# Narrow-head attention of two layers in row tiles of 32 partitions, with transposed scores and the values stationary

**Profile.** How to read it: one execution, slowest core, us unless ns; L and a number is a source line. 1 busy time by engine, 2 the same in 40 slices (tenths; PEclk the granted TensorE clock), 3 DMA queues, 4 the chain that set the end, 5 groups by cost and what they waited for, 6 DMA issues and landing times.

```text
span 1776.9 us, 21720 instructions
## 1 busy us (share of the span) xinstructions
PE 1396.5 (79%) x7028; PEld 1068.9 (60%) x7032; DVE 1187.1 (67%) x2672; ACT 591.7 (33%) x1743; POOL 365.0 (21%) x276
## 2 busy tenths in 40 slices
PE   3378873888738887388878999998969687786998
PEld 2245652456524565245657888886756566575887
DVE  6775557756577565775647777778576665756776
ACT  1234432344323443234432222221515142431322
POOL 1020010200102001020034544532020110205441
PEclk9799986899868998689988999997889788887999
DMA  9200000000000000000035111110000000000110
GB/s 317 97 7 1 1 1 0 6 0 0 1 0 6 0 0 1 0 0 0 0 113 132 44 53 44 44 53 1 1 6 0 6 0 6 0 0 27 45 35 24
DMA packets 59358, 47.65 MB, mean 27 GB/s; under 512 B 6896, under 2 KB 56464, under 8 KB 58672
## 3 DMA queue, kind: packets, MB, share of 16 engines
q1 hardware_dynamic: 59312, 47.16, 8.9%
HBM read 46.09 MB, written 1.05 MB: 27 GB/s over the span
## 4 chain that ended last, share of the span: by engine, by line
PE 57%; DVE 20%; issue 17%; ACT 3%; POOL 1%; DMA 0%; DVEq 0%; SPq 0%; POOLq 0%
PE bank L673 47%; PE bank L842 5%; DVE pairs L1326 2%; PE bank L991 2%; PE bank L827 1%; ACT pairs L1057 1%; POOL pairs L615 1%; DVE pairs L1545 1%; DVE pairs L1332 1%; DVE pairs L1320 1%; DVE pairs L1319 1%; ACT pairs L1245 1%; PE bank L698 1%; DVE pairs L1482 1%; DVE pairs L1557 1%
## 5 line engine op out<-in xcount | busy, mean ns | idle before, releaser
L673 PE MATMUL bank<-parts 128*128 128x512 f32 (+1 forms) x2400 | 427.5, 341 | 19.3 <-DVE arena L1671 13.3
L673 PEld LDWEIGHTS bank<-parts 128*128 128x128 f32 x2400 | 375.5, 193 | 71.2 <-DVE arena L1671 14.2
L673 PE MATMUL bank<-pairs 128*128 128x128 f32 (+3 forms) x1600 | 333.2, 349 | 17.6 <-ACT pairs L1057 11.9
L1057 ACT ACTIVATE pairs<-bank 128x512 f32<-128x512 f32 (+4 forms) x264 | 137.5, 538 | 521.5 <-PE bank L673 171.9
L615 POOL TENSOR_TENSOR pairs<-pairs,neg_half 128x1 f32<-128x1 f32 x104 | 62.2, 598 | 1098.7 <-DVE pairs L1327 1098.7
L673 PEld LDWEIGHTS bank<-pairs 128*128 128x128 f32 x1600 | 225.6, 204 | 85.4 <-issue 68.6
L673 PE MATMUL bank<-arena,pairs 128*128 128x512 f32 (+3 forms) x636 | 229.3, 513 | 18.9 <-ACT pairs L1057 9.8
L673 PEld LDWEIGHTS bank<-arena,pairs 128*128 128x128 f32 (+1 forms) x640 | 115.8, 187 | 112.2 <-issue 76.8
L1703 DVE SCALAR_TENSOR_TENSOR x_sb<-bank,arena,x_sb 128x256 f32<-128x256 f32 x400 | 165.8, 476 | 21.0 <-PE bank L673 19.6
L842 PE MATMUL bank<-arena,pairs 128*128 128x256 f32 x512 | 119.9, 382 | 20.1 <-ACT pairs L1057 20.1
L583 POOL TENSOR_TENSOR parts<-arena,ones 128x768 fp32r<-128x768 f32 x50 | 93.5, 1869 | 199.5 <-PE bank L673 192.2
(11 more groups left out here) (157 smaller groups left out, 1736.6 us busy)
## 6 DMA issues: line engine op xcount, KB each, us to landing
arena<-L_ffn_weg SPq DMA_DIRECT2D x32, 128.0 KB, 2.1
arena<-L_ffn_weu SPq DMA_DIRECT2D x32, 128.0 KB, 2.3
arena<-L_ffn_wed SPq DMA_DIRECT2D x32, 128.0 KB, 2.3
arena<-L_ffn_W SPq DMA_DIRECT2D x2, 1024.0 KB, 6.0
arena<-ctx SPq DMA_DIRECT2D x16, 128.0 KB, 2.2
arena<-L_xattn_Wq SPq DMA_DIRECT2D x1, 2048.0 KB, 13.8
arena<-L_xattn_Wo SPq DMA_DIRECT2D x1, 2048.0 KB, 17.5
arena<-L_ffn_wq SPq DMA_DIRECT2D x1, 2048.0 KB, 11.0
```

The source lines that it names most:

```text
L673: ins = pe.matmul(o, l, r, start=(k == 0), stop=(k == len(pairs) - 1))
L1057: return act.activation(o, src, ACT.Copy, scale=scale)
```

**Timings so far.**

| | before |
|---|---|
| device time, median of 3 runs | 1778.82 us (1777.81 to 1783.08) |
| the profiled execution | 1778.84 us, span 1776.9 us |
| TensorE (PE) busy | 1396.5 us, 79% of the span |
| TensorE weight loads (PEld) | 1068.9 us, 60% |
| VectorE (DVE) | 1187.1 us, 67% |
| ScalarE (ACT) | 591.7 us, 33% |
| GpSimd (POOL) | 365.0 us, 21% |
| chain that ended last | PE 57%, DVE 20%, issue 17%, ACT 3%, POOL 1% |
| mean granted TensorE clock | 0.884 of full speed |

**Task.**

```python
def _L0_xattn_ref(...):            # NH = 16 heads of HD = 16; T = S = 128 per sequence
    ...
    scores = jnp.einsum('bhsd,bhtd->bhst', q, k) / scale
    scores = jnp.clip(scores, -50.0, 50.0)
    ...
    scores = jnp.where(attend, scores, -10000.0)
    scores = jnp.clip(scores, -50.0, 50.0)
    probs = jax.nn.softmax(scores, axis=-1)
    ...
    ctx = jnp.einsum('bhst,bhtd->bhsd', probs, v)
    ...
    delta = _nan_clean(ctx @ Wo.T + bo)
    ...
def _L2_xattn_ref(q, k, v, Wq, Wk, Wv, Wfc, bfc):   # HEADS = 32, GROUPS = 8, HEAD_DIM = 8
    ...
    kh = jnp.repeat(kh, GROUP_HEADS, axis=1)
    vh = jnp.repeat(vh, GROUP_HEADS, axis=1)
    score = jnp.einsum('bhqd,bhkd->bhqk', qh, kh) / math.sqrt(HEAD_DIM)
    attn = jax.nn.softmax(score, axis=-1)
    out = jnp.einsum('bhqk,bhkd->bhqd', attn, vh)
    out = out.transpose(0, 2, 1, 3).reshape(N, S_, EMBED)
    return out @ Wfc.T + bfc
...
def reference(x, ctx_2048, ...):   # x: (8, 128, 256) f32
    x = x + _L0_xattn_ref(_layernorm(x, axis=-1), ctx_2048, ...)
    x = x + _L0_ffn_ref(_layernorm(x, axis=-1), ...)
    x = x + _L1_xattn_ref(_layernorm(x, axis=-1), ctx_2048, ...)
    x = x + _L1_ffn_ref(_layernorm(x, axis=-1), ...)      # attention and 32 experts
    x = x + _L2_xattn_ref(_layernorm(x, axis=-1), ctx_2048, ctx_2048, ...)
    x = x + _L2_ffn_ref(_layernorm(x, axis=-1), ...)
    x = x + _L3_xattn_ref(_layernorm(x, axis=-1), ctx_2048, ...)
    x = x + _L3_ffn_ref(_layernorm(x, axis=-1), ...)      # 16 experts
    return x
```

**Modification.**

- Layer 0: the queries are written into only two versions per block of 32 partitions (the other head of the pair zeroed by the column qsel). Each score product contracts over 32 partitions (`rows`), eight products of 256 columns for each sequence, four of them on four different blocks of partitions and into four banks. ScalarE takes the exponential straight from PSUM, and VectorE then clips the exponentials to exp(-50) and exp(50). The values become the stationary operand (17 columns) and the exponentials the moving one (128 columns). The result has queries along its columns, so it is copied out by ScalarE and turned back by four transposes.
- Layer 2: the queries of the four heads of each group are padded to blocks of 32 partitions by padded weights (wqp2, wkp2, filled once by GpSimd). A first pass of sixteen products of 256 columns over 32 partitions gives scores from which VectorE takes the negated maxima. They are transposed and added to the query tile as extra rows of the contraction, whose partners in the keys are ones (ksel). A second pass of eight products of 512 columns gives transposed, shifted scores; ScalarE takes eight exponentials of 512 columns from PSUM; eight products with the values stationary (9 columns, the last one of ones) and 512 moving columns follow. The results are copied and turned back by eight transposes for each sequence.
- Both expansions, the eight copies of turned probabilities and the 32 transposes for each sequence of layer 2 go. VectorE clears four tiles once ahead of phase 2. PACE has new numbers for the new order.

```diff
...
-            w.va = w.v[:, 0:16 * 17].rearrange("p (h d) -> p h d", h=16)
+            w.va = w.v.rearrange("p (h d) -> p h d", h=16)
...
+        EXP_BANK = (1, 0)
...
         sg = [pairs[:, PARTS + k * 512:PARTS + (k + 1) * 512] for k in range(2)]
         hid = [pairs[:, PARTS + k * 512:PARTS + (k + 1) * 512] for k in range(2, 4)]
-        wq2, wk2, wkx2, wv2, wo2 = take(DC, D), take(DC, 64), take(DC, D), take(DC, 64), take(DC, D)
+        wq2, wk2, wkp2, wv2, wo2 = take(DC, D), take(DC, 64), take(DC, P), take(DC, 64), take(DC, D)
+        wqp2 = take(DC, 4, P)
...
-        def expand_queries(eng, w, m):
-            return eng.tensor_tensor(w.big0[:, m * 1024:(m + 1) * 1024].rearrange("p (h q) -> p h q", h=8),
-                                     w.big2[:, m * P:(m + 1) * P].unsqueeze(1).to_broadcast([P, 8, P]),
-                                     hmask0[:].unsqueeze(2).to_broadcast([P, 8, P]), ALU.mult)
-        def expand_keys(eng, w, m):
-            return eng.tensor_tensor((w.big0, w.big1)[m].rearrange("p (h k) -> p h k", h=16),
-                                     w.kx[:, m, :].unsqueeze(1).to_broadcast([P, 16, P]),
-                                     hmask2[:].unsqueeze(2).to_broadcast([P, 16, P]), ALU.mult)
         def _(pool):
...
                 yield
                 yield
-                pool.wait_ge(st("cross_qs", p), nth(i, 1))
-                expand_queries(pool, W[p], 1).then_inc(st("cross_wide1", p), 1)
-                yield
                 yield
...
+            for n, t in enumerate((wqp2, wkp2)):
+                pool.memset(t, 0.0).then_inc(s("padded"), 1)
+                pool.wait_ge(s("padded"), n + 1)
             for c in range(DC):
-                pool.tensor_copy(wkx2[:, c, :].rearrange("p (g r d) -> p g r d", g=8, r=4),
-                                 wk2[:, c, :].rearrange("p (g d) -> p g d", g=8).unsqueeze(2).to_broadcast([P, 8, 4, 8]))\
-                    .then_inc(s("wkx2"), 1)
+                pool.tensor_copy(wkp2[:, c, :].rearrange("p (j n) -> p j n", j=4)[:, :, 0:16],
+                                 wk2[:, c, :].rearrange("p (j n) -> p j n", j=4)).then_inc(s("padded"), 1)
+                for r in range(4):
+                    ins = pool.tensor_copy(wqp2[:, c, r, :].rearrange("p (j g d) -> p j g d", j=4, g=4)[:, :, 0:2, :],
+                                           wq2[:, c, :].rearrange("p (j g r d) -> p j g r d", j=4, g=2, r=4)[:, :, :, r, :])
+                ins.then_inc(s("padded"), 1)
             def l2x(i, p):
                 yield
-                yield
-                pool.wait_ge(st("cross_keys", p), nth(i, 1, TURNS))
-                expand_keys(pool, W[p], 1).then_inc(st("cross_wide1", p), 1)
             def rest(i, p):
                 yield
...
                              [(wq0[:, c, m * P:(m + 1) * P], w.hT[:, c, :]) for c in range(DC)])
-                for j in range(4):
-                    yield
-                    if j == 0:
+                for n in range(8):
+                    yield
+                    m, j = n // 4, n % 4
+                    rows = slice(32 * j, 32 * j + 32)
+                    if n == 0:
-                    m = j // 2
-                    if j % 2 == 0:
-                        pe.wait_ge(st(f"cross_wide{m}", p), nth(i, 1))
-                    mm(b[j][:], [(w.kT[:, m, :], w.big0[:, j * 512:(j + 1) * 512])]).then_inc(st("l0x_scores", p), 1)
+                    if n < 2:
+                        pe.wait_ge(st(f"cross_wide{n}", p), nth(i, 1))
+                    ins = pe.matmul(b[j][:, m * D:(m + 1) * D], w.kT[rows, m, :], w.big0[rows, m * D:(m + 1) * D],
+                                    start=True, stop=True)
+                    if m:
+                        ins.then_inc(st("l0x_scores", p), 1)
                 for j in range(4):
                     yield
-                    pe.wait_ge(st("l0x_exp", p), nth(i, 4, j))
-                    for h in range(4 * j, 4 * j + 4):
-                        ins = mm(b[0][:, h * 17:(h + 1) * 17], [(w.big1[:, h * P:(h + 1) * P], w.va[:, h, :])])
+                    pe.wait_ge(st("l0x_clip", p), nth(i, 4, j))
+                    for n in range(4):
+                        h, k = 8 * (n // 2) + 2 * j + n % 2, j * 512 + n * P
+                        ins = pe.matmul(b[0][32 * n:32 * n + 17, j * P:(j + 1) * P], w.va[:, h, 0:17],
+                                        w.big1[:, k:k + P], start=True, stop=True)
+                yield
+                pe.wait_ge(st("cross_o", p), nth(i, 1))
+                for j in range(4):
+                    ins = pe.transpose(b[1][:, j * P:(j + 1) * P], w.big0[:, 512 + j * P:512 + (j + 1) * P], ident[:])
+                ins.then_inc(st("cross_back", p), 1)
                 yield
                 yield
...
                 yield
-                pe.wait_ge(s("wkx2"), 2)
+                pe.wait_ge(s("padded"), 6)
-                for m in range(DC):
-                    ins = mm(b[3][:, m * P:(m + 1) * P],
-                             [(wkx2[:, c, m * P:(m + 1) * P], w.ct[:, c, :]) for c in range(DC)])
-                ins.then_inc(st("cross_k", p), 1)
+                mm(b[3][:, 0:P], [(wkp2[:, c, :], w.ct[:, c, :]) for c in range(DC)]).then_inc(st("cross_k", p), 1)
                 mm(b[2][:, 0:64], [(w.ct[:, c, :], wv2[:, c, :]) for c in range(DC)]).then_inc(st("cross_v", p), 1)
                 yield
                 yield
-                for m in range(DC):
-                    ins = mm(b[1][:, m * P:(m + 1) * P],
-                             [(wq2[:, c, m * P:(m + 1) * P], w.hT[:, c, :]) for c in range(DC)])
+                for r in range(4):
+                    ins = mm(b[1][:, r * P:(r + 1) * P], [(wqp2[:, c, r, :], w.hT[:, c, :]) for c in range(DC)])
-                def scores(u):
-                    if u == 0:
+                for k in range(8):
+                    yield
+                    a, j = k // 4, k % 4
+                    rows = slice(32 * j, 32 * j + 32)
+                    if k == 0:
+                        pe.wait_ge(st("cross_keys", p), nth(i, 1, TURNS))
+                        pe.wait_ge(st("cross_qs", p), nth(i, 1))
+                    if k == 2:
-                        pe.wait_ge(st("cross_qs", p), nth(i, 1, TURNS))
-                    if u >= 2:
-                        pe.wait_ge(st("gqa_exp", p), eighth(i, u - 2))
-                    if u % 4 == 0:
-                        pe.wait_ge(st(f"cross_wide{u // 4}", p), nth(i, 1, TURNS))
-                    big = (w.big0, w.big1)[u // 4]
-                    mm(b[u % 2][:], [(w.qT[:, u // 4, :], big[:, (u % 4) * 512:(u % 4 + 1) * 512])])\
-                        .then_inc(st("gqa_s", p), 1)
-                def turn_probs(u):
-                    pe.wait_ge(st("gqa_exp", p), eighth(i, u))
-                    if u >= 1:
-                        pe.wait_ge(st("gqa_pTs", p), eighth(i, u - 1))
+                    if a:
+                        pe.wait_ge(st("gqa_max", p), eighth(i, j))
+                    for r in (2 * a, 2 * a + 1):
+                        ins = pe.matmul(b[j][:, (r % 2) * D:(r % 2 + 1) * D], w.big2[rows, r * P:(r + 1) * P],
+                                        w.kx.rearrange("p a b -> p (a b)")[rows, :], start=True, stop=True)
+                    ins.then_inc(st("gqa_s", p), 1)
+                yield
+                pe.wait_ge(st("gqa_max", p), eighth(i, 7))
+                for r in range(4):
+                    ins = pe.transpose(b[0][:, r * P:(r + 1) * P], w.big2[:, 512 + r * P:512 + (r + 1) * P], ident[:])
+                ins.then_inc(st("cross_wide0", p), 1)
+                def scores(f):
+                    g, j = f // 4, f % 4
+                    rows = slice(32 * j, 32 * j + 32)
+                    if f == 0:
+                        pe.wait_ge(st("cross_wide1", p), nth(i, 1, TURNS))
+                    if f >= 2:
+                        pe.wait_ge(st("gqa_exp", p), eighth(i, f - 2))
+                    pe.matmul(b[EXP_BANK[f % 2]][:], w.kx[rows, g, :], w.big2[rows, 0:512], start=True, stop=True)\
+                        .then_inc(st("gqa_pT", p), 1)
+                def values(f):
+                    pe.wait_ge(st("gqa_exp", p), eighth(i, f))
+                    j = f % 4
+                    g = 2 * j + f // 4
+                    ins = pe.matmul(b[2 + f // 4][32 * j:32 * j + 9, :], w.v[:, g * 32:g * 32 + 9],
+                                    (w.big0, w.big1)[f // 4][:, j * 512:(j + 1) * 512], start=True, stop=True)
+                    if j == 3:
+                        ins.then_inc(st("gqa_pv", p), 1)
+                def back(a):
+                    pe.wait_ge(st("cross_o", p), nth(i, 2, TURNS + a))
                     for r in range(4):
-                        k = (u % 2) * 512 + r * P
-                        ins = pe.transpose(b[PT_BANK][:, r * P:(r + 1) * P], w.big2[:, k:k + P], ident[:])
-                    ins.then_inc(st("gqa_pT", p), 1)
-                def values(u):
```

(188 more changed lines are left out.)

74 lines of the change are left out of this document (26 added, 48 removed).

**Predicted.** TensorE was taken to set the pace, nearly gapless after layer 0's VectorE expansion and in layer 2's units. Four turns of 5 + 3.5 us gave 34 us, less a little padding: 1745 us, range 1708 to 1790.

**Outcome.** The edit cost 6.5% of the run time.

| | before | after |
|---|---|---|
| device time, median | 1778.3 us (1777.3 to 1783.1) | 1895.0 us (1892.3 to 1897.6) |
| the profiled execution | 1778.84 us, span 1776.9 us | 1892.34 us, span 1890.4 us |
| mean granted TensorE clock | 0.884 | 0.832 |
| VectorE, ScalarE, GpSimd busy | 1187.1, 591.7, 365.0 us | 1094.0, 545.1, 317.3 us |
| TensorE busy | 1396.5 us | 1510.4 us |

The changed kernel is slower: ratio 1.0645, 95% interval 1.0629 to 1.0662. VectorE, ScalarE and GpSimd have less to do, TensorE is busy longer. From the page of the changed kernel: TensorE's busy time, its granted clock in 40 slices (tenths of full speed), and the groups of the new second pass of layer 2 (scores, then values).

The account below looks back on a forecast made before the run.

Parts of the forecast that it names:

- the price of a product: Layer 2 units, 37 us: become 48 products a turn, up to 1.02 us per instruction pair; one after another 43 to 49 us.
- little overlap in the second pass: Layer 2, second pass: alternates with value products and exponentials, so little overlap; layer 2 gains 3.5 us a turn.
- Layer 0: Layer 0 attention: gains about 2 us a turn if products run serially, about 8 if four run side by side; 5 taken.
- Start of layer 2: Start loses VectorE's 2.28 us expansion and the stretched norm (3.71 us, twice in a turn), together some 6 us.
- The other way that was named: No overlap, switches stall TensorE, lower clock; layer 2 loses 10 us/turn, layer 0 gains 2: 1810 us; chance slower 0.20.

**Why the prediction was wrong.**

The forecast was 1745 us, faster by 34 us; the kernel took 1895 us, ratio 1.0645 (1.0629 to 1.0662).

**Main cause.** In the second pass of the layer 2 attention, score products that contract over 32 partitions alternate one by one with value products, and in five of the eight passes TensorE's granted clock stays at or near half (1.2 GHz): 30.8 us for a sequence, 29.43 us of them busy, against 19.2 us for a sequence at full clock. With only the score products made to contract over 128 partitions, same number and same columns, the clock came back and the kernel took 1810.4 us, 85 us less (a single time). With the value products too, so that both have one form, it took 1799.2 us. Making the value products alone larger did not help (1929.9 us), nor did scaling the exponent alone (1891.9 us).

**Where the 117 us are.** The layer 0 half alone made the kernel 10 us faster than before (1768.3 us). The new layer 2 with whole-array products in its second pass costs 1799.2 - 1768.3 = 31 us more than the old one. The other 1895.0 - 1799.2 = 96 us go with the partial products of that pass: 85 us with the score products' 32 partitions (by a single time, 1810.4 us) and 11 us with the values' 9 columns. Of the 96 us, 81 us lie in the second passes themselves (223.6 us in all against 142.5 us) and some 12 us behind them, where the half clock lasts into the next work: in the first turn 21.1 us at 0.75 against 17.8 us at 1.00 for the same work.

**Step that failed: the price of a product.** The forecast priced the layer 2 products at up to 1.02 us, read from a stretch of the old kernel whose granted clock was 1.00. One after another they were to take 43 to 49 us a turn, at worst 12 us more than before, and half of that was to come back at the start of the layer. In the new second pass one costs 1.88 to 2.07 us in the passes at half clock, and the stage of layer 2 and the attention of layer 3 lost 125.6 us over its four turns, 31 us a turn, where a gain of 3.5 us a turn was forecast. The new work was given the clock of the old. The clock is not all of it: with whole-array products, nearly all at full clock in that pass, layer 2 still cost 31 us more than the old one, 7.7 us a turn.

**Right: little overlap in the second pass.** The forecast said that scores and values in turn would hardly overlap. With the same products in another order, two score products side by side, then two value products, the kernel took 1821.1 us, 74 us less than the change: four instructions took 2.08 us where two had taken 2.07 us, still at half clock (0.55). So the overlap was there to be had, and the order gave it away. The Trainium skill, TensorE: Matmul & The Clock Gate, says in Part 3 that products on different blocks of 32 rows run concurrently; the trace agrees with this number.

**Layer 0: right in direction, too large.** The forecast gave this half 5 us a turn; 9.1 us over four turns came in the trace, 2.3 us a turn. The scores went side by side (sixteen instructions in 1.15 us), and in the first turn the first sequence was divided by its sums at 45.77 instead of 51.15 us. The second came at 56.83 instead of 56.62 us. Two things stand there that the forecast had not: the last of its score products comes in TensorE's order behind the first sequence's output product, and TensorE ran at half clock from 44.3 to 57.3 us (granted 0.50), where the kernel before had 1.00. How much each costs was not tried.

**Start of layer 2: too large.** The forecast had the start of the layer gain 6 us a turn from work taken off VectorE. The norm that had run beside GpSimd's writing of the wide keys fell from 3.71 to 0.43 us. But from the last write of a turn to the first scores of the next it went only from 11.15 to 9.73 us, 1.4 us: the padded query projection is sixteen instructions, 3.78 us, where eight took 2.07 us.

**The other way that was named**, small products that do not overlap and a lower clock, had the right sign, but 1810 us. It blamed waits at each switch between scores and values. There are hardly any: TensorE is busy 29.43 of 30.8 us.

**Still open** is whether the clock goes by the form of a product on 32 partitions or by how many partitions work: a product over all 128 with zeros outside its 32 was not tried. Two score products at once, on 64 partitions, left it at 0.55 in the second turn. Open too is what makes the clock fall and rise around such products: two of the eight passes ran at full clock throughout, one fell to half and came back within the pass, and with whole-array products in the second pass (1799.2 us) the clock still fell once in the maxima's score products on 32 partitions, with no wait ahead of them (at 1355.93 us).

**What to carry to other kernels.**

Products on a part of the array are not to be priced by rows of full ones at full clock alone: a second sum at half clock is the other end of the range, and here most of the second passes went by it. Row and column tiles paid here only where several stood next to each other in the order; alternating them one by one gave serial time and a turn of form each. Work taken from VectorE and GpSimd bought little in layer 2, where TensorE sets the pace and got longer work.

**What the runs showed of the hardware.**

- Score products on 32 partitions in turn with value products of 9 columns kept TensorE nearly gapless (29.43 of 30.8 us) and at 1.2 GHz; with the same score columns over 128 partitions it was at 2.4 GHz behind the first two score products (3.78 us), after the same waits. A pass that began at full clock could keep it (19.2 us at 1.00), but did not always: the first pass of all fell to half and came back (27.3 us at 0.69).
- Value products of 128 instead of 9 stationary columns did not bring the clock back (0.54 and 0.53 in the two passes of the second turn).
- A change of form costs TensorE time: at full clock a score and a value product take 1.72 us in one form and 2.01 us in two, about 0.14 us a change. The Trainium skill, TensorEngine Tiling (Array Packing), Key Properties, says that changing the tiling mode drains the engine; the trace agrees as far as this 0.14 us.
- Two value products on different column blocks overlap as well as two score products on different row blocks: four instructions in 1.88 us at half clock, where two had taken as long.
